# Windowed attention block: attend matmuls with stationaries of two heads, gelu of two steps at once, value transfers regrouped

**Profiler page.** One profiled execution on the slowest core, in us unless ns is written; L12 is line 12 of the kernel. 1 busy time (PEld: TensorE's weight loads), 2 busy tenths in 40 slices (PEclk: granted clock), 3 DMA queues, 4 the chain that ended last, 5 costly groups with the idle time before them and its releaser, 6 DMA issues.

```text
span 9499.4 us, 484917 instructions
## 1 busy us (share of the span) xinstructions
PE 9298.8 (98%) x190464; PEld 7580.1 (80%) x190464; DVE 8099.0 (85%) x28705; ACT 7560.7 (80%) x14330; POOL 4798.2 (51%) x4115
## 2 busy tenths in 40 slices
PE   8999999999999999999999999999999999999999
PEld 6888888888788878888888888888888888888887
DVE  7888888888888888888888888888888888888887
ACT  6888888888788887888888888788888877878887
POOL 4555555555555545555555555555555555555554
PEclk9999999999999999999999999999999999999999
DMA  5777777777777777777777777777777777777776
GB/s 149 185 185 184 185 186 185 186 185 186 184 185 186 184 184 185 185 185 185 185 186 185 184 185 184 185 186 186 185 185 186 186 184 184 184 184 186 185 185 170
DMA packets 4215498, 1744.91 MB, mean 184 GB/s; under 512 B 3403680, under 2 KB 4149792, under 8 KB 4215456
## 3 DMA queue, kind: packets, MB, share of 16 engines
q1 hardware_dynamic: 3003040, 1442.21, 59.2%
q10 hardware_dynamic: 1212416, 302.12, 14.8%
HBM read 894.05 MB, written 660.60 MB: 164 GB/s over the span
## 4 chain that ended last, share of the span: by engine, by line
PE 50%; SPq 33%; DMA 10%; issue 5%; ACT 1%; DVE 0%; POOL 0%; POOLq 0%; ACTq 0%; DVEq 0%
SPq L255 10%; DMA kmask<-knat 10%; PE ps L723 10%; SPq L277 9%; PE ps L698 6%; PE ps L683 5%; PE ps L668 5%; PE ps L711 5%; PE ps L673 4%; PE ps L736 4%; PE ps L764 4%; PE ps L656 3%; SPq L265 2%; PE ps L744 2%; SPq L247 2%
## 5 line engine op out<-in xcount | busy, mean ns | idle before, releaser
L331 POOL TENSOR_TENSOR gn_rstd<-gn_var,minus_half 128x4 f32<-128x4 f32 x1024 | 1034.7, 1010 | 3990.2 <-DVE gn_var L546 3990.2
L723 PEld LDWEIGHTS ps<-turned,vd 128*64 128x64 f32 x65536 | 2080.0, 138 | 594.4 <-ACT turned L408 517.2
L723 PE MATMUL ps<-turned,vd 128*64 128x36 f32 x65536 | 2287.2, 227 | 1.8 <-ACT turned L408 1.8
L408 ACT ACTIVATE turned<-ps 64x288 f32<-64x288 f32 x4096 | 1719.2, 420 | 92.5 <-PE ps L711 46.2
L339 POOL TENSOR_TENSOR wgt<-prob,total 128x288 f32<-128x288 f32 x2048 | 1420.4, 715 | 666.8 <-DVE total L577 666.8
L591 DVE TENSOR_SCALAR vd<-vc,cst 128x512 f32<-128x512 f32 x4096 | 1696.8, 476 | 0.0
L382 ACT ACTIVATE qbd<-ps,cst 128x480 f32<-128x480 f32 x2048 | 1267.8, 674 | 195.9 <-PE ps L668 195.9
L698 PEld LDWEIGHTS ps<-kmask,qbd 128*32 128x32 f32 x65536 | 962.6, 109 | 500.7 <-DMA kmask<-knat 315.0
L554 DVE TENSOR_SCALAR xn<-ps,gn_mean,gn_rstd 128x90 f32<-128x90 f32 x4096 | 1219.3, 360 | 141.0 <-POOL gn_rstd L331 141.0
L711 PE MATMUL ps<-cst,wgt 128*128 128x128 f32 x8192 | 1297.4, 280 | 0.0
L698 PE MATMUL ps<-kmask,qbd 128*32 128x60 f32 x65536 | 1122.0, 220 | 146.5 <-DMA kmask<-knat 141.3
(11 more groups left out here) (68 smaller groups left out, 14171.5 us busy)
## 6 DMA issues: line engine op xcount, KB each, us to landing
o_scr<-att ACTq DMA_DIRECT2D x2048, 144.0 KB, 3.6
canvas<-o_scr SPq DMA_DIRECT2D x512, 576.0 KB, 6.0
vc<-v_scr SPq DMA_DIRECT2D x4096, 60.0 KB, 2.2
v_scr<-vnat SPq DMA_DIRECT2D x1024, 180.0 KB, 3.4
kmask<-knat SPq DMA_DIRECT2D x4096, 45.0 KB, 4.1
xin<-in_x SPq DMA_DIRECT2D x512, 320.0 KB, 3.7
xres<-in_x SPq DMA_DIRECT2D x512, 320.0 KB, 3.2
out_y<-xres SPq DMA_DIRECT2D x512, 320.0 KB, 3.6
```

The source lines that it names most:

```text
L408: ins = nc.scalar.activation(view(turned[r], 64 * g, 64, g * NT, (TCOLS, 2), (2 * NT, 16), (1, NT)), view(ps, 64 * g, 64, TB, (144, 2), (N ...
L723: ins = nc.tensor.matmul(ps[64 * e:64 * e + 64, to:to + 36], vd[r // 2][:, at:at + C], view(turned[r], 0, P, ((k * 4 + a) * 2 + e) * 18, ( ...
```

**Old kernel.**

| what | value |
|---|---|
| time, median of 3 (range) | 9493.82 us (9487.66 to 9530.99) |
| profiled execution, its own time | 9501.18 us |
| its span | 9499.4 us |
| granted TensorE clock, share of full | 0.998 |
| busy: PE, PEld | 9298.8 us (98%), 7580.1 us (80%) |
| busy: DVE, ACT, POOL | 8099.0 us (85%), 7560.7 us (80%), 4798.2 us (51%) |
| DMA engines' busy share, queue 1 and queue 10 | 59.2%, 14.8% |
| longest wait of Sync's queue: L255, for ACT knat L398 | 491.2 us in 507 times |
| ACT ln_wide L438 (the widening) | 261.4 us, 512 times |
| chain that ended last | PE 50%; SPq 33%; DMA 10%; issue 5% |

**Task.**

```python
x = x + _L0_conv_ref(_gn(x), ...)          # _gn: 32 groups of 2 channels over the image

def _L0_conv_ref(x, w_qkv, pos_embedding, w1, b1, ln_g, ln_b, w2, b2):
    qkv = jnp.einsum('bhwc,oc->bhwo', x, w_qkv)
    win = qkv[:, ri[:, None, :, None], ri[None, :, None, :], :]
    ...
    attn = jnp.einsum('bhwid,bhwjd->bhwij', q, k) * HEAD_DIM ** (-0.5) + bias
    attn = jax.nn.softmax(attn, axis=-1)
    out = jnp.einsum('bhwij,bhwjd->bhwid', attn, v)
    outf = out.transpose(0, 3, 1, 4, 2).reshape(b, WS * WS * INNER, GRID * GRID)
    tmp = outf.reshape(b, INNER, WS, WS, GRID, GRID).transpose(0, 4, 5, 2, 3, 1)
    canvas = jnp.zeros((b, HW, HW, INNER), out.dtype)
    canvas = canvas.at[:, ri[:, None, :, None], ri[None, :, None, :], :].add(tmp)
    h1 = jnp.einsum('bhwc,oc->bhwo', canvas, w1) + b1
    h1 = layer norm of h1 over its 32 channels * ln_g + ln_b
    h1 = jax.nn.gelu(h1, approximate=False)
    return jnp.einsum('bhwc,oc->bhwo', h1, w2) + b2
```

**Change tried.** The stationaries of attend hold two heads (32 columns) instead of four (64). The turned weights have columns of their own for the other pair of heads, so a matmul moves 72 columns instead of 36, and its result goes to one of four groups of 32 partitions instead of two of 64. copy_w becomes four copies of 32 partitions instead of two of 64; in even steps VectorE makes two of the four for rounds 0 and 2. widen_v makes two passes instead of four. The scratch of values is laid out by pairs of heads: one put and four gets a step, instead of two and eight. Gelu of two steps runs in every second step, with the output stage one step later. The widening of the rstd moves from ScalarE to GpSimd. The stores of the attention's output are four a step as before, all after round 3, two from ScalarE and two from Sync. Some orders within the step change as well.

```diff
     QCOLS = PAIRS * GP
     SCOLS = PAIRS * 2 * HEADS * UNIT
     ECOLS = PAIRS * 2 * HEADS * 2 * NT
-    TCOLS = 288
+    VPAIR = 2 * HD
+    VROW = 2 * IMGS * HD
+    TCOLS = 576
     HCOLS = 4 * PX
     PARTS, PART = 3, 108
     NWIN = 128
     FEAT = NT * NWIN
     HALF = NT * C * NWIN
-    LAG_PROJ, LAG_SCORE, LAG_AV, LAG_HID, LAG_OUT = 1, 2, 3, 5, 6
+    LAG_PROJ, LAG_SCORE, LAG_AV, LAG_HID, LAG_RES, LAG_OUT = 1, 2, 3, 5, 6, 7
+    FIRST = 8
...
 
-            def put_v(i, par, j):
+            def put_v(i, par):
                 q = (par - LAG_PROJ) % 2
-                ready, free = steps(i, par, LAG_PROJ), landed(i, par, LAG_PROJ + 2, HEADS)
-                sp.wait_ge(v_copied[j], ready)
+                free = landed(i, par, LAG_PROJ + 2, 2)
                 for g in range(2):
                     after(sp, v_in[g][q], free)
-                dst = bass.AP(v_scr[q], j * 8 * HD, [[IMGS * C, GP], [IMGS * HD, HEADS], [1, 8 * HD]])
-                sp.dma_start(dst, view(vnat[j], 0, GP, 0, (8 * HD, HEADS), (1, 8 * HD))).then_inc(v_put[j][q], 16)
+                sp.wait_ge(v_copied[1], steps(i, par, LAG_PROJ))
+                dst = bass.AP(v_scr[q], 0, [[VROW, GP], [(GP + 1) * VROW, 2], [1, VROW]])
+                sp.dma_start(dst, view(vnat[q], 0, GP, 0, (VROW, 2), (1, VROW))).then_inc(v_put[q], 16)
 
             def get_v(i, par):
                 q = (par - LAG_SCORE) % 2
                 put = landed(i, par, LAG_SCORE) if isinstance(i, int) else landed(i + 1024, par, LAG_SCORE) - 8192
                 after(sp, v_wide[1], steps(i, par, LAG_SCORE, 2))
-                for j in range(2):
-                    sp.wait_ge(v_put[j][q], put)
+                sp.wait_ge(v_put[q], put)
                 for g in range(2):
-                    for h in range(HEADS):
-                        src = bass.AP(v_scr[q], g * 45 * IMGS * C + h * IMGS * HD,
-                                      [[IMGS * C, UNIT], [10 * IMGS * C, 4], [1, IMGS * HD]])
-                        sp.dma_start(view(vc[q], g * 64 + h * HD, UNIT, 0, (IMGS * HD, 4), (1, IMGS * HD)),
+                    for hp in range(2):
+                        src = bass.AP(v_scr[q], (hp * (GP + 1) + g * 45) * VROW,
+                                      [[IMGS * HD, VPAIR], [10 * VROW, 4], [1, IMGS * HD]])
+                        sp.dma_start(view(vc[q], g * 64 + hp * VPAIR, VPAIR, 0, (IMGS * HD, 4), (1, IMGS * HD)),
                                      src).then_inc(v_in[g][q], 16)
+
+            def put_o(i, par, lag):
+                q = (par - lag) % 2
+
+                sp.wait_ge(av_copied[3], steps(i, par, lag))
+                for e in range(2):
+                    dst = bass.AP(o_scr[q], HALF + e * 64, [[NWIN, VPAIR], [VPAIR * NWIN, 2 * NT], [1, 64]])
+                    sp.dma_start(dst, view(att[q], 64 * e + 32, VPAIR, 0, (64, 2 * NT), (1, 64))).then_inc(o_put[1][q], 16)
...
             def iteration(i, par):
+                if runs(i, par, LAG_AV + 1):
+                    put_o(i, par, LAG_AV + 1)
                 if runs(i, par, LAG_SCORE):
                     get_v(i, par)
-                if runs(i, par, LAG_HID):
-                    load_res(i, par, LAG_HID)
+                if runs(i, par, LAG_RES):
+                    load_res(i, par, LAG_RES)
                 if runs(i, par, LAG_PROJ):
-                    put_v(i, par, 0)
+                    mask_k(i, par, 0)
                 if runs(i, par, -1):
                     load_x(i, par, -1)
                 if runs(i, par, LAG_AV + 1):
                     get_o(i, par, LAG_AV + 1)
                 if runs(i, par, LAG_PROJ):
-                    mask_k(i, par, 0)
-                    put_v(i, par, 1)
+                    put_v(i, par)
                     mask_k(i, par, 1)
                 if runs(i, par, LAG_OUT):
                     store(i, par, LAG_OUT)
...
+
                 for w in range(2):
-                    ins = nc.gpsimd.tensor_tensor(
-                        view(wgt[j], 0, P, w * PAIRS * P + 2 * w, (16, 32), (5, 3), (1, 3)),
-                        view(prob[j], 0, P, w * NT, (18, 32), (3, 3), (1, 3)),
-                        view(total[j], 0, P, w, (2, 32), (0, 3), (0, 3)), ALU.mult)
+                    for hh in range(2):
+                        ins = nc.gpsimd.tensor_tensor(
+                            view(wgt[j], 0, P, w * PAIRS * P + 4 * w + hh, (VPAIR, 16), (10, 3), (2, 3)),
+                            view(prob[j], 0, P, hh * 18 + w * NT, (36, 16), (3, 3), (1, 3)),
+                            view(total[j], 0, P, hh * 2 + w, (4, 16), (0, 3), (0, 3)), ALU.mult)
                 ins.then_inc(weighted[j], 1)
...
+            def widen_rstd(i, par):
+                pool.wait_ge(ln_rstd_ready, steps(i, par, LAG_HID))
+                after(pool, ln_spread, steps(i, par, LAG_HID, 1))
+                nc.gpsimd.tensor_tensor(view(ln_wide, 0, PART, 0, (HID, PARTS * 4), (1, HID)),
+                                        view(ln_rstd, 0, PART, 0, (1, PARTS * 4), (0, HID)),
+                                        view(nought, 0, PART, 0, (0, PARTS * 4), (0, HID)), ALU.add).then_inc(ln_wide_ready, 1)
...
             def copy_v(i, par, j):
                 q = (par - LAG_PROJ) % 2
                 act.wait_ge(v_done[j], steps(i, par, LAG_PROJ))
-                after(act, v_put[j][1 - q], landed(i, par, LAG_PROJ + 1))
-                nc.scalar.activation(view(vnat[j], 0, GP, 0, (HD, 8), (8 * HD, HEADS), (1, HD)),
+                if j == 0:
+                    after(act, v_put[q], landed(i, par, LAG_PROJ + 2))
+                nc.scalar.activation(view(vnat[q], 0, GP, j * 8 * HD, (HD, 8), (IMGS * HD, HEADS), (1, HD)),
                                      view(ps, 0, GP, VY, (C, 8), (HD, HEADS), (1, HD)), ACT.Copy).then_inc(v_copied[j], 1)
...
             def copy_w(i, par, r):
+
                 act.wait_ge(w_turned[r], steps(i, par, LAG_AV))
                 after(act, av_done[r], steps(i, par, LAG_AV, 1))
-                for g in range(2):
-                    ins = nc.scalar.activation(view(turned[r], 64 * g, 64, g * NT, (TCOLS, 2), (2 * NT, 16), (1, NT)),
-                                               view(ps, 64 * g, 64, TB, (144, 2), (NT, 16), (1, NT)), ACT.Copy)
+                for g in range(1 if shared(par, r) else 2):
+                    for hp in range(2):
+                        at = 64 * g + 32 * hp
+                        ins = nc.scalar.activation(
+                            view(turned[r], at, 32, (2 * hp + g) * NT, (TCOLS, 2), (4 * NT, 16), (1, NT)),
+                            view(ps, at, 32, TB, (144, 2), (NT, 16), (1, NT)), ACT.Copy)
                 ins.then_inc(w_copied[r], 1)
 
             def copy_av(i, par, lag, r):
                 q = (par - lag) % 2
                 act.wait_ge(av_done[r], steps(i, par, lag))
-                after(act, o_put[r // 2][1 - q], landed(i, par, lag + 1, 2))
-                nc.scalar.activation(view(att, 0, P, r * 32, (NWIN, NT), (1, 32)),
-                                     view(ps, 0, P, OB, (1, NT), (NT, 32)), ACT.Copy).then_inc(av_copied[r], 1)
-
-            def put_o(i, par, lag, half):
+                if r == 0:
+                    for k in range(2):
+                        after(act, o_put[k][q], landed(i, par, lag + 2, 2))
+                nc.scalar.activation(view(att[q], 0, P, r * 16, (64, 2), (P, NT), (1, 16)),
+                                     view(ps, 0, P, OB, (144, 2), (1, NT), (NT, 16)), ACT.Copy).then_inc(av_copied[r], 1)
+
+            def put_o(i, par, lag, e):
                 q = (par - lag) % 2
 
-                act.wait_ge(av_copied[2 * half + 1], steps(i, par, lag))
-                for e in range(2):
-                    dst = bass.AP(o_scr[q], half * HALF + e * 64, [[NWIN, C], [C * NWIN, NT], [1, 64]])
-                    act.dma_start(dst, view(att, 64 * e, 64, half * 64, (NWIN, NT), (1, 64))).then_inc(o_put[half][q], 16)
+                act.wait_ge(av_copied[3], steps(i, par, lag))
...
-            def widen_rstd(i, par):
-                act.wait_ge(ln_rstd_ready, steps(i, par, LAG_HID))
-                after(act, ln_spread, steps(i, par, LAG_HID, 1))
-                nc.scalar.activation(view(ln_wide, 0, PART, 0, (HID, PARTS * 4), (1, HID)),
-                                     view(ln_rstd, 0, PART, 0, (1, PARTS * 4), (0, HID)), ACT.Copy).then_inc(ln_wide_ready, 1)
-
             def gelu(i, par):
-                act.wait_ge(ln_scaled, steps(i, par, LAG_OUT))
-                after(act, y_done[1], steps(i, par, LAG_OUT, 1))
-                nc.scalar.activation(act_hid[:, :], hid_sc[:, :], ACT.Gelu, bias=lnb[:, :],
-                                     scale=lng[:, :]).then_inc(gelu_done, 1)
+
+                act.wait_ge(ln_scaled, steps(i, par, LAG_OUT - 1))
+                after(act, y_done[1], steps(i, par, LAG_OUT + 1))
+                for lag in (LAG_OUT, LAG_OUT - 1):
+                    q = (par - lag) % 2
```

(138 more changed lines are left out.)

2 lines of the change are left out of this document (removed).

**Effect.** New time over old: 1.0255, so slower.

The changed kernel takes 9748.13 us (median of 3, 9741.3 to 9750.91) against 9493.82 us before: ratio 1.0255, interval 1.0214 to 1.0297. It is 254 us slower, outside the range of the prediction and on the other side of before.

The account below looks back on a forecast made before the run. The prediction took TensorE, Sync and ScalarE all to reach 16 to 16.4 us a step, added 1 us for waiting on each other, and got 17.4 us, over 512 steps 8900 us, range 8550 to 9350.

Parts of the forecast that it names:

- Attend itself: Attend matmuls on TensorE: 0.58 us a batch instead of 1.06, four batches saving 2.0 us a step and leaving 16.2.
- ScalarE's work: ScalarE: copies plus 2.5 us a step, table loads minus 1.28, widening minus 0.5; busy time from 14.8 to 15.5 us.
- attends 1 and 3 would stall behind the copies: TensorE before attends 1 and 3: the copies ahead double to 1.7 us and will now stall it.
- adding 1 us for all waiting: Whole step: TensorE, Sync and ScalarE at 16 to 16.4 us wait for each other; 1 us added gives 17.4.
- VectorE was forecast to fall: VectorE: four fewer widenings of 0.41 us and two more copies on average, from 15.8 to 15.0 us a step.
- Sync's rest: Sync's queue: four fewer value loads, one put fewer, two stores more; from 17.6 to about 16.4 us a step.
- The strongest way to the other side: ScalarE keeps its 3.4 us of waits a step, beside both gelus in one step: 18.9 us, 9680 us; slower 0.11.

**Why the prediction was wrong.**

**The main cause of the outcome.** The change made attend cheaper on TensorE, as forecast, but TensorE then waited for other engines, 1049 us in all against 201 us before. Two things held it back. Copying the turned weights to SBUF in pieces of 32 partitions instead of 64 raised ScalarE's copies from 8 to 14 a step: with ScalarE's copies halved again the kernel took 9317 us, 431 us less than the changed kernel's 9748 us. And VectorE's two copies for attend round 2, made in every second step, stand between the first and the second softmax of the step: with those alone back on ScalarE the kernel took 9443 us, 305 us less, and 0.6% faster than before. Either price alone is larger than the 254 us by which the change lost. With both undone the kernel took 9078 us, 4.5% faster than before and inside the range that was forecast.

**Attend itself: right in kind, a little too large.** The prediction took the cost of a batch of 32 attend instructions from the score matmuls, which have the same form (stationaries of 32 columns, four column groups), and got 0.58 us and 2.0 us saved a step. (Four times 1.06 less 0.58 us is 1.9, not 2.0.) The chain shows batches of 0.65 and 0.72 us, and the group's busy time fell from 2287.2 to 1478.9 us, 1.58 us a step. TensorE's whole busy time fell by less, 608 us or 1.19 us a step, so that 16.97 us are left where 16.2 were forecast. The busy times of groups overlap at their edges, and why 0.4 us a step of attend's saving do not show in the whole was not taken apart. The page "TensorEngine Tiling (Array Packing)" of the Trainium skill, section Key Properties, says that different tiles can load weights and multiply in parallel. The trace fits it: 32 instructions of 72 columns on four groups in 0.72 us are 22.5 ns each, where 36 columns on two groups took 33 ns. But a weight load became shorter as well (109 ns against 138 ns), and no run separates the two.

**ScalarE's work: right.** 15.5 us a step was forecast, and 7895.9 us over 512 steps are 15.4. A copy cost 418 ns with 32 partitions and 420 ns with 64, as assumed. That attends 1 and 3 would stall behind the copies was forecast too, and they do, 1025 times for 557 us.

**The step that failed: adding 1 us for all waiting.** The prediction summed the work of each engine, found TensorE, Sync and ScalarE all at 16 to 16.4 us, and added 1 us for their waiting on each other: 17.4 us, which leaves 1.2 us of waiting beside TensorE's 16.2. In fact a step takes 19.02 us, 2.05 us above TensorE's own 16.97. So half of the miss of 1.6 us is TensorE's work and half is waiting, and the waiting turns the sign: 16.97 + 1.2 us would still have been 9300 us, faster than before.

What the sum could not see is the order of work. The chain that sets the long step runs through three engines: copies of q and of the turned weights on ScalarE, table load and first exponential, sums, maximum and subtraction on VectorE, copies again on ScalarE, attend and the matmuls behind it on TensorE. Work placed in that chain delays the end even where its engine has time to spare over the step, until another path is the longer one. VectorE was forecast to fall to 15.0 us and came to 15.4, less than the 15.8 of before, and its 0.93 us of copies still cost 1.19 us per even step (305 us over 256 steps). The first copy of K, 0.47 us, cost 0.45 us per even step: with the first exponential put ahead of it an execution at a like clock took 9627 us against 9741. The copies of the turned weights on ScalarE, about half of which stand in the chain (15% of the span), cost 431 us for 1564 us of work. A share of 81% busy, for both VectorE and ScalarE, said nothing of where the work stands.

The Trainium skill, page "Perfetto Trace Analysis", section "Identifying the Most-Contended Engine", says to find the limit by the highest occupancy, but to judge TensorE by its weight loads and not by its busy matmuls. By that rule VectorE and ScalarE, at 81% each, come ahead of TensorE's weight loads at 69%. The runs agree that the lost time is with these two engines; what a copy costs by its place the shares do not tell.

**Sync and the transfers: the wrong neighbour.** The chain of before went through Sync's queue for a third, and the prediction counted Sync's rest among the three limits. In the changed kernel Sync's queue waited 2092 us for the K copy instead of 491 us, and neither it nor any transfer is on the chain. Less this waiting of 4.1 us a step, Sync has 14.9 us of the step, where 16.4 were forecast: it was no limit. No run gave the transfers back alone, so what their regrouping is worth is not shown.

**The strongest way to the other side was the right one, in kind.** It was put at 9680 us, from ScalarE keeping all its waits, with a chance of 0.11. The measured time is 68 us above that, and ScalarE did keep its waits: 3.6 us a step (19.02 less 15.42), against 3.8 before. It also named the two gelus in one step; they are not a cause: with one gelu in each step the kernel took 10042 us, 294 us more, as table loads of 1.28 us a step come back and the granted clock is lower (0.987 against 0.996).

**What was known ahead of the run.** Adding six copies of 0.42 us on ScalarE ahead of attend could have been priced from before: with sixteen copies instead of eight, and nothing else changed, the kernel before took 10052 us, 555 us more. About a third of ScalarE's extra work (1611 us) reached the end there, and 28% in the changed kernel (431 of 1564 us).

**What stays open.** With both causes undone a step is 17.73 us, still 0.74 us above TensorE's work. The chain there is PE 55% and DVE 29%, and 290 of the 379 us for which TensorE is idle are spent waiting for VectorE's statistics of the group norm, once a step (507 times). No run took that further. The halved copies put heads 2 and 3 in the wrong columns, so that price is that of the copies, not of a form of the kernel that could be used. Of the other parts of the change, the move of the widening to GpSimd, the regrouped stores and the output stage one step later were not undone alone. And whether VectorE's copies for round 0 help was not tried.

**What to carry to other kernels.**

When a change moves work from the busiest engine to engines with slack, do not add up shares: walk the chain of waits through one step and ask of each moved instruction who waits for what comes behind it on that engine. Here 0.93 us of copies on an engine that was busy 81% of the time made everything behind them on that engine late; they cost 1.19 us and took 0.84 us off the other. And a layout that needs smaller groups of partitions pays per instruction, not per element: here a copy of 32 partitions took 418 ns and one of 64 took 420 ns.

**What the hardware showed.**

- In the kernel with one gelu in each step the granted clock fell to 0.58 of full over 4012.7 to 4016.8 us, near the lower of its two levels (1.2 GHz), and was 1.00 in the windows before and after. TensorE had been busy for only 2.47 of the 3.7 us before. A batch of attend took 1.19 us there instead of 0.72 us. The windows of that kernel (length, then busy time of PE, PEld, DVE, ACT and POOL, granted clock, DMA share, GB/s):

```profile
4009.00:4012.70 3.70, 2.47 (x19) 1.48 (x17) 3.11 (x18) 3.62 (x8) 2.97 (x3) 1.00 0.73 249
4012.70:4016.80 4.10, 4.02 (x102) 3.14 (x103) 2.50 (x7) 2.61 (x8) 1.41 (x4) 0.58 0.27 63
```

  Its mean clock was 0.983 to 0.988 in four executions, against 0.996 in the changed kernel and 0.998 before.
- The time goes with the granted clock. The kernel with the first exponential ahead of the K copy took 9626.53 us at a clock of 0.995, 9670.20 us at 0.990 and 9692.98 us at 0.987, the same program each time. That is 66 us for 0.008; by this estimate 0.987 against 0.996 accounts for some 75 of the 294 us that one gelu in each step cost. What TensorE did in the executions at the lower clock, none of which was profiled, is open.
- A table load cost 1.28 us and no more: in the changed kernel 1.31 us pass from the end of the K copy to the start of the exponential. The page "ScalarE: Activation LUTs" of the Trainium skill, section "What ACT_TABLE_LOAD costs", gives about 2.66 us for a switch, of which 1.28 us are the load and the rest a drain. The trace agrees on the load and shows no time for a drain here.
- GpSimd's multiply of the weights in four strided pieces took 464 ns each (128x144), against 715 ns for each of two pieces of twice the size: 1760.8 us in all instead of 1420.4 us, off the chain.
